# Right-hand rows kept whole in fp32, one fp32 one-hot product in place of three bf16 ones

**Profiler page.** The page is one execution under the profiler, slowest core; times in us unless marked ns, Lnnn a source line. Parts: engine busy times, 40 slices in busy tenths (PEclk is TensorE's granted clock), DMA queues, the critical chain, the costliest instruction groups (busy, mean ns, idle before and its releaser), DMA issues. The chain is left out here.

```text
span 1381.2 us, 24442 instructions
## 1 busy us (share of the span) xinstructions
PE 1167.0 (84%) x5749; PEld 850.2 (62%) x5749; DVE 1066.4 (77%) x2230; ACT 835.7 (61%) x3248; POOL 796.0 (58%) x839
## 2 busy tenths in 40 slices
PE   7969799888988888988888898889879970999994
PEld 4537577666766766666666676667655670565652
DVE  5957889998999999999899999999956840044445
ACT  1521279888788888888798788888851330222220
POOL 5217777777777777777777777777405105013133
PEclk9988999999999999999999999999995755899997
DMA  6576678877788877777888877788425104445420
GB/s 164 202 236 189 165 192 207 208 204 205 189 206 204 206 206 203 200 193 209 200 205 206 204 196 203 204 201 205 129 76 182 46 14 173 114 113 154 120 83 16
DMA packets 162479, 235.91 MB, mean 171 GB/s; under 512 B 39798, under 2 KB 131203, under 8 KB 161605
## 3 DMA queue, kind: packets, MB, share of 16 engines
q1 hardware_dynamic: 118292, 127.65, 32.8%
q0 software_dynamic: 41216, 104.68, 30.2%
q10 hardware_dynamic: 2880, 2.66, 0.6%
HBM read 187.01 MB, written 48.91 MB: 171 GB/s over the span
## 5 line engine op out<-in xcount | busy, mean ns | idle before, releaser
L1450 ACT ACTIVATE e_prod<-gathered_rows,e_prod 128x64 f32<-128x64 f32 x2728 | 670.4, 334 | 5.7
L1010 POOL DMA_INDIRECT gathered_rows<-d_xl,e_idx x576 | 549.5, 954 | 175.6 <-issue 162.2
L1394 PE MATMUL bank<-e_prod,e_selt 128*128 128x260 f32 x1408 | 357.7, 399 | 40.6 <-ACT e_prod L1450 17.6
L1394 PEld LDWEIGHTS bank<-e_prod,e_selt 128*128 128x128 f32 x1408 | 269.1, 196 | 92.1 <-issue 43.5
L1340 PE MATMUL bank<-e_xr,e_sel 128*128 128x256 bf16 x2112 | 298.2, 279 | 1.3
L1345 PE MATMUL bank<-gathered_rows,ident 128*128 128x256 f32 x704 | 220.6, 396 | 48.8 <-DMA gathered_rows<-d_xl,e_idx 34.1
L1340 PEld LDWEIGHTS bank<-e_xr,e_sel 128*128 128x128 bf16 x2112 | 208.2, 100 | 75.5 <-issue 10.4
L1099 DVE TENSOR_REDUCE e_score<-e_edge 128x16 f32<-128x1024 f32 x176 | 212.4, 1207 | 0.3
L1010 POOL DMA_INDIRECT gathered_rows<-d_xl,src_cols x128 | 123.1, 961 | 71.4 <-issue 36.8
L1345 PEld LDWEIGHTS bank<-gathered_rows,ident 128*128 128x128 f32 x704 | 108.1, 194 | 70.6 <-DMA gathered_rows<-d_xl,e_idx 48.4
L1841 POOL DMA_INDIRECT out_dram<-f_out,f_index x32 | 44.5, 1391 | 161.0 <-DVE f_out L1956 105.0
(11 more groups left out here) (324 smaller groups left out, 1120.6 us busy)
## 6 DMA issues: line engine op xcount, KB each, us to landing
e_xr<-d_xr SPq DMA_DIRECT2D x176, 192.0 KB
d_hist<-e_acc SPq DMA_DIRECT2D x176, 130.0 KB
e_drow<-d_rel SPq DMA_DIRECT2D x176, 128.0 KB
w_rows<-in_L_ffn_w_dram SPq DMA_DIRECT2D x16, 1024.0 KB, 7.5
gathered_rows<-d_xl,e_idx POOLq DMA_INDIRECT x576
d_in<-zero SPq DMA_DIRECT2D x6, 1032.0 KB, 4.9
e_rows<-d_rows SPq DMA_DIRECT2D x22, 192.5 KB
d_xr<-a_xr SPq DMA_DIRECT2D x20, 192.0 KB, 2.1
```

The costliest lines, as they stand in the source:

```text
L1010: pool.indirect_dma_start(xl[:, q.slot * G + g, :], None, m.d_xl, bass.IndirectOffsetOnAxis(ap=column, axis=0)).then_inc(gathered[q.slot], 16)
L1394: last = pe.matmul(ps_agg[b], selt[:, b, g, :], flat(prod[:, b, g, :, :]), start=(g == 0), stop=(g == G - 1))
L1450: last = act.activation(prod[:, b, g, h, 0:HEAD], xl[:, q.slot * G + g, h * HEAD:h * HEAD + HEAD], ACT.Copy, scale=prod[:, b, g, h, HEAD:H ...
```

**Starting point.**

| what | value |
|---|---|
| median of 3 runs | 1384.61 us (1381.42 to 1393.35) |
| profiled execution | 1382.97 us, its span 1381.2 us |
| busy in the window 500 to 700 us | PE 173.57, DVE 186.00, ACT 163.34, POOL 151.82 of 200 us |
| the same window, TensorE's granted clock | 0.98 |
| edge stage, first to last gather | about 97 to 987 us |

**Computes.**

```python
xl = (x @ W_l).reshape(N, HEADS, HEAD_DIM)      # N = 2500, 4 heads of 64
xr = (x @ W_r).reshape(N, HEADS, HEAD_DIM)
e = xl[src] + xr[dst]
e = jnp.where(e >= 0, e, NEG_SLOPE * e)
score = jnp.einsum('ehd,hd->eh', e, att)
m = jax.ops.segment_max(score, dst, num_segments=N)
ex = jnp.exp(score - m[dst])
denom = jax.ops.segment_sum(ex, dst, num_segments=N)
alpha = ex / (denom[dst] + SM_EPS)
agg = jax.ops.segment_sum(alpha[:, :, None] * xl[src], dst, num_segments=N)
```

**Modification.** The right rows are stored and loaded as one fp32 row of 256 values (1024 bytes) instead of three bf16 parts (1536 bytes). In the front stage the subtractions and the copy that made the middle and low parts go. In the edge stage `sel` is fp32, and one fp32 product per group stands in place of three bf16 products.

```diff
--- before.py
+++ after.py
@@ -42,7 +42,6 @@
 SUBS_PAD = CHUNKS * P
 QUAD_EDGES = G * P
 ROW = DIM + HEADS
-ROW3 = 3 * DIM
 HCOLS = HEAD + 1
 ACC = HEADS * HCOLS
 PEN = P + 1
@@ -163,7 +162,7 @@
     m.weights_in = [ctx.enter_context(nc.semaphore(f"weights_in{q}")) for q in range(2)]
     m.met = ctx.enter_context(nc.semaphore("met"))
     m.d_xl = dram("d_xl", (PAD, ROW))
-    m.d_xr = dram("d_xr", (PAD, ROW3), BF16)
+    m.d_xr = dram("d_xr", (PAD, DIM))
     m.d_rel = dram("d_rel", (SUBS_PAD, P), BF16)
     m.d_rows = dram("d_rows", (SUBS_PAD, ROWS))
     m.d_hist = dram("d_hist", (QUADS * P, ACC))
@@ -238,7 +237,7 @@
     sb = lambda name, shape, dt=F32: ctx.enter_context(nc.sbuf_tensor(name, shape, dt))
     s = sem_set(nc, m.front, "sur", "ends att blank ones ident tri ids iotas later zeros half var rstd xn aug chain "
                 "wa scaled norm fixed endsps passed walkps places shifts gathered links shiftps turned turnps taken linksps tables stored "
-                "xtps xt right left hi keys rest mid xr xl peak")
+                "xtps xt right left keys xr xl peak")
     FOURS = TILES // 4
     fill = [semaphore(nc, m.front, f"sur_fill{b}") for b in range(FOURS)]
     weights = [semaphore(nc, m.front, f"sur_weights{k}") for k in range(2)]
@@ -312,9 +311,8 @@
     ve = sb("a_ve", [P, TILES])
     rs = sb("a_rs", [P, TILES])
     neghalf = sb("a_neghalf", [P, 4])
-    rest = sb("a_rest", [P, 2, DIM])
     xl = sb("a_xl", [P, 4, ROW])
-    xr3 = sb("a_xr3", [P, 4, ROW3], BF16)
+    xr = sb("a_xr", [P, 4, DIM])
 
     ps_x = m.bank[0]
     ps_l = m.bank[1]
@@ -380,7 +378,7 @@
             for n in range(TILES):
                 sp.wait_ge(s["xr"], n + 1)
                 settle(sp, m)
-                sp.dma_start(m.d_xr[n * P:n * P + P, :], xr3[:, n % 4, :]).then_inc(stored_r[n % 4], 16)
+                sp.dma_start(m.d_xr[n * P:n * P + P, :], xr[:, n % 4, :]).then_inc(stored_r[n % 4], 16)
                 if n == 6:
                     sp.wait_ge(s["zeros"], 5)
                 if n >= 6 and n % 2 == 0 and (n - 6) * 2 * P < blank:
@@ -468,17 +466,6 @@
                     dve.tensor_scalar(m.xn[:, n, 0:DIM], m.x[:, n, :], mv[:, n, 0:1], rs[:, n:n + 1],
                                       ALU.subtract, ALU.mult).then_inc(s["xn"], 1)
 
-            def remainder(n):
-                dve.wait_ge(s["hi"], n + 1)
-                if n >= 2:
-                    dve.wait_ge(s["xr"], n - 1)
-                dve.tensor_tensor(rest[:, n % 2, :], ps_rk[n % 2][:, 0:DIM], xr3[:, n % 4, 0:DIM], ALU.subtract).then_inc(s["rest"], 1)
-
-            def last_part(n):
-                dve.wait_ge(s["mid"], n + 1)
-                dve.tensor_tensor(xr3[:, n % 4, 2 * DIM:3 * DIM], rest[:, n % 2, :], xr3[:, n % 4, DIM:2 * DIM],
-                                  ALU.subtract).then_inc(s["xr"], 1)
-
             def peak(n):
 
                 valid = LAST if n == TILES - 1 else P
@@ -669,10 +656,7 @@
                     variances(b)
                 if n % 4 == 2 and b < FOURS:
                     normals(b)
-                remainder(n)
-                if n >= 1:
-                    last_part(n - 1)
-                    peak(n - 1)
+                peak(n)
                 if n == 0:
                     held_lanes()
                 if 1 <= n <= 5:
@@ -702,8 +686,6 @@
                     step_ends((4, 5))
                 if n == 18:
                     link_columns()
-            last_part(TILES - 1)
-            peak(TILES - 1)
             lanes_and_links()
 
         @block.tensor
@@ -767,8 +749,8 @@
             def products(n):
                 pe.wait_ge(s["xt"], n + 1)
                 if n >= 2:
-                    pe.wait_ge(s["rest"], n - 1)
                     pe.wait_ge(s["keys"], n - 1)
+                    pe.wait_ge(s["xr"], n - 1)
                 for h in range(2):
                     last = pe.matmul(ps_rk[n % 2][:, :], m.xnt[:, n, h * P:h * P + P], w_rk[:, h, :, :].rearrange("p k c -> p (k c)"),
                                      start=(h == 0), stop=(h == 1))
@@ -810,11 +792,7 @@
                 act.copy(m.keys[:, n, :], ps_rk[n % 2][:, DIM:2 * DIM]).then_inc(s["keys"], 1)
                 if n >= 4:
                     act.wait_ge(stored_r[n % 4], n // 4 * 16)
-                act.copy(xr3[:, n % 4, 0:DIM], ps_rk[n % 2][:, 0:DIM]).then_inc(s["hi"], 1)
-
-            def middle_part(n):
-                act.wait_ge(s["rest"], n + 1)
-                act.copy(xr3[:, n % 4, DIM:2 * DIM], rest[:, n % 2, :]).then_inc(s["mid"], 1)
+                act.copy(xr[:, n % 4, :], ps_rk[n % 2][:, 0:DIM]).then_inc(s["xr"], 1)
 
             def left_part(n):
                 act.wait_ge(s["left"], n + 1)
@@ -830,7 +808,6 @@
                 if n + 1 < TILES:
                     rows_turned(n + 1)
                 right_part(n)
-                middle_part(n)
                 left_part(n)
 
 
@@ -890,8 +867,8 @@
     idx = [sb(f"e_idx{q}", [P, SUBS_RUN], I32) for q in range(2)]
     xl = m.ring
     drow = sb("e_drow", [P, 4, QUAD_EDGES], BF16)
-    xr = sb("e_xr", [P, 4, ROW3], BF16)
-    sel = sb("e_sel", [P, 2, QUAD_EDGES], BF16)
+    xr = sb("e_xr", [P, 4, DIM])
+    sel = sb("e_sel", [P, 2, QUAD_EDGES])
     edge = sb("e_edge", [P, 2, G, DIM])
     score = sb("e_score", [P, 2, HEADS, SUBS_RUN])
     rows = sb("e_rows", [P, 2, ROWS])
@@ -1336,9 +1313,7 @@
                     pe.wait_ge(s["relu"], 2 * q.k - 3)
                 for g in (2, 3, 0, 1):
                     out = ps_edge[b][g // 2][:, g % 2 * DIM:g % 2 * DIM + DIM]
-                    for part in range(3):
-                        last = pe.matmul(out, sel[:, b, g * P:g * P + P], xr[:, r, part * DIM:part * DIM + DIM],
-                                         start=(part == 0), stop=(part == 2 and g >= 2))
+                    last = pe.matmul(out, sel[:, b, g * P:g * P + P], xr[:, r, :], start=True, stop=(g >= 2))
                     if g < 2:
                         if g == 0:
                             pe.wait_ge(gathered[q.slot], (q.turn + 1) * 64)
```

**Forecast.** GpSimd's indirect gathers, 5.03 us a quad, were taken to bound the edge loop. 1384.6 us less 7 us in the front plus 4 us leaking through in the loop gave about 1382 us, range 1366 to 1405 us.

**After the run.** New time over old: 1.0087, so slower.

The kernel after takes 1400.79 us (median of 24, 1389.70 to 1408.91) where the kernel before takes 1385.22 us (median of 24, 1381.04 to 1398.44): ratio of the means 1.0087, 95% interval 1.0061 to 1.0112, about 12 us slower. The executions of either kernel lie in two groups some 10 us apart, at 1381 to 1387 and 1389 to 1398 us before, 1390 to 1395 and 1399 to 1409 us after; the profiled ones (1382.97 and 1393.14 us, spans 1381.2 and 1391.4 us) are both from the lower group, and the 10.2 us between their spans are what the traces can account for.

A forecast was written before the change was run, and what follows sets the result against it.

The forecast's parts named there:

- The pace before: Edge loop: GpSimd's indirect gathers set the pace, 1.26 us each, four a quad, 5.03 us a quad.
- The price of an fp32 product: Edge loop, TensorE: 0.43 us against 0.33 us for three bf16 products, 0.42 us more a quad; cycle 3.93 to 4.35 us.
- The price of the selection: Edge loop, VectorE: writing the selection in fp32 takes 430 ns against 355 ns, about 0.07 us more a quad.
- The front stage: Before the edge loop: two VectorE subtractions and a ScalarE copy fewer per node tile, 7 us saved.
- 4 us leaking through in the loop: Edge loop: closing steps of each 8-quad run use up most of the slack, so 4 us of added work counts.
- the way to a slower time that the forecast had named: Closing steps: TensorE and VectorE stall each other, a run 40.2 to about 41.6 us, 31 us, total 1408; over 1% slower 0.22.
- the gathers' own time: Edge loop, GpSimd: gathers counted at 1.26 us each, 5.03 us a quad, with no change to their issue.
- The smaller loads of the right rows: Edge loop loads: 192 to 128 KB a quad, helping the gathers land but not their issue.

**Why the prediction was wrong.**

The forecast was 1382 us, no change. It came out 12 us slower by the means (medians 1400.79 against 1385.22 us, ratio 1.0087), inside the given range but not the way forecast. In this part a run is eight quads, "the twenty runs" are quads 8 to 168, and the numbers of quads and runs come from one trace of each kernel. Gathers halved means that from the 17th quad on only two of a quad's four gathers are issued.

**The pace before: right.** The forecast took GpSimd's indirect gathers, 5.03 us a quad, for the limit of the edge loop. With the gathers halved, the kernel before took 1349.5 us in place of 1384.76 us beside it.

**The price of an fp32 product: right.** It was read from the identity products, 0.43 us against 0.33 us for three bf16 products, and holds in the trace after. By the rounded starts that is 0.40 us a quad, not 0.42; TensorE's cycle in plain quads went from 3.93 to 4.34 us, where 4.35 us was forecast.

**The price of the selection (VectorE's one-hot comparison): mis-sized.** It was taken from another comparison with a 32-bit output, over 98 partitions: 430 ns. It measured 481 ns against 355 ns for bf16, so 0.13 us a quad and not 0.07. The Trainium skill, in VectorE: DVE Perf Modes, section "What auto-detection actually checks", says that a one-source operation runs at four elements a cycle only if all its tensors are 16-bit, and at two otherwise with both in SBUF. An estimate by that page's 0.96 GHz is 133 ns more for 512 columns; the trace agrees with 126 ns.

**The front stage: right.** 7 us saved was forecast, and the first scores came 6.2 us earlier.

**The step that failed: 4 us leaking through in the loop.** The loop took 17.9 us longer. The forecast compared a plain quad's 4.35 us with the gathers' 5.03 us and let the closing steps of each run pass as a small remainder. The comparison had to be made over a run: with the gathers halved a run took 38.5 us before and 40.8 us after, and the gathers take 40.2 us. The slack was 1.7 us a run, and the change took 2.3 us. After the change the gathers no longer were the limit: from 300 to 900 us TensorE waited once for gathered rows, 34 times before. Of the 12.0 us that the twenty runs lost, 7.8 us are there at the pace of the halved kernel (816.7 against 808.9 us); the other 4.2 us come only with all gathers in place and are not explained.

**The main cause: the fp32 product on TensorE.** With all gathers in place, the product without the selection's added cost made the loop 9.5 us longer, the fp32 selection with the old bf16 products 5.4 us, both together 17.9 us. With the gathers halved, the product alone brought the twenty runs from 770.9 to 813.0 us, the fp32 selection alone only to 784.2 us, both together to 816.7 us. TensorE's 0.4 us a quad is not added up (it would be over 3 us a run). It removes TensorE's lead over VectorE. Once a run (the closing step) TensorE must turn the scores for VectorE's scan, an instruction that stands behind the next quad's edge products. At one such hand-over with the gathers halved, those products began 0.48 us ahead of the completed scores in the kernel before and 1.34 us behind them in the kernel after. With the product alone VectorE then waited 15.0 us in 8 waits and another 14.9 us in 7 waits at the turns of the loop, together 29.9 us in 15 runs, where the kernel before had 0.7 us and none at the turns, all with the gathers halved (the loop's body is 16 quads, so a turn comes every second run). The wait at the turns has no releaser in the profile, so that TensorE ends it is likely and not shown; with all gathers in place it is 21.5 us in 15 runs after and absent before and with the selection alone, while the wait for the turned scores is 5.8 us. How the loss divides between the two is open. That was the way to a slower time that the forecast had named, the two engines stalling each other at the closing steps, at 31 us where the loop lost 17.9 us; its chance had been put at 0.22 for over 1%.

**A term put at nothing: the gathers' own time.** The forecast took a gather's time as given. While VectorE writes the fp32 selection, gathers that overlap it last longer: 1.002 us on average with the fp32 selection alone and 0.996 us in the kernel after, against 0.969 us before; gathers that overlap none took 0.950 us in all three. Over the twenty runs the gathers took 805.7 us before, 810.8 us with the fp32 selection alone and 810.9 us after. With the selection alone they still set the pace, and this is the whole loss there (4.8 us); in the kernel after they no longer did (820.9 us). Why the selection holds them up is open.

**The first eight quads.** There TensorE also does the global layer's context products, and their time went from 38.4 to 43.0 us. With the product but the old selection cost it was 41.1 us, with the selection alone 38.3 us. The kernel after with its gathers halved later on does the same work there and took 41.2 us, so traces of the same work differ by 1.8 us. About 3 us are the product's; the forecast had nothing for them.

The smaller loads of the right rows (128 for 192 KB a quad) were not tried alone. DMA engines were busy 0.75 of the window 500 to 700 us after, 0.79 before, and the gathers did not get faster.

What stays open: the medians differ by 15.6 us, the means by 12.1 us, the spans of the two traces by 10.2 us. The traces account for the 10.2 us only.

**What to carry to other kernels.**

Here a run is eight quads of the edge loop. When another engine sets the pace, measure the slack of the rest over the longest repeating period, the closing steps included, and not in the plain iteration: here 0.7 us a plain quad looked like plenty, and 1.7 us a run of eight was all there was. Leaving out half of the pacing engine's work gives that slack in one run. Before adding work to an engine that hands something to another once in a while, look at what stands ahead of the hand-over in its program: a small added cost can turn its lead into a wait. Check the pacing engine's own instructions too: a wider write on VectorE made the gathers on GpSimd longer, and 8 ns a gather came to 5 us. And a cheaper-looking instruction count (one product for three) is a loss if the wider type costs four times each, as here (0.43 against 0.11 us).

**What the runs showed that was not expected.**

- One fp32 product of 256 columns holds TensorE for 0.43 us, a bf16 one for 0.11 us, so one fp32 product costs more than three bf16 ones; its weight loads took 195 ns each, two a product, where a bf16 one took 100 ns. The Trainium skill, in TensorE: Matmul & The Clock Gate, section "Weight-path perf modes — Fast Weight Load (FWL) and DoubleRow", has the faster load only for types other than fp32; the trace agrees, 100 against 195 ns.
- The bf16 products ran as fast with the one-hot weights read from every second 16-bit element of an fp32 matrix as from a packed one: 278 and 279 ns mean, weight loads 100 ns in both.
- The stage after the edge loop is not of fixed length. From the last quad's scores to the end it took 384.6 us in the kernel after, 401.1 us in the same kernel with half the gathers, which does not change that stage. In the latter, TensorE's granted clock stayed at 0.53 and 0.52 (0.5 is the lower of its two levels, 1.2 of 2.4 GHz) in the two stretches of 40 us from 80 us behind the last scores, where in the kernel after it was 0.76 and 0.50; in the 40 us ahead of them TensorE had been busy 28.7 us at 0.79 in both. The kernel before with its gathers halved took 399.7 us there, the other five kernels 384 to 389 us. This is larger than the whole effect of the change, so parts of a span are compared by stage.
